# Expert tiles ordered by the token block of their first row, with the return of four blocks moved into the tile stage, on one Trainium2 core

**Trace summary.** One profiled execution on the slowest core, in us unless ns is written; L12 is line 12 of the kernel. 1 busy time (PEld: TensorE's weight loads), 2 busy tenths in 40 slices (PEclk: granted clock), 3 DMA queues, 4 the chain that ended last, 5 costly groups with the idle time before them and its releaser, 6 DMA issues.

```text
span 467.8 us, 9775 instructions
## 1 busy us (share of the span) xinstructions
PE 395.2 (84%) x2612; PEld 344.3 (74%) x2612; DVE 277.4 (59%) x1081; ACT 223.5 (48%) x529; POOL 242.3 (52%) x288
## 2 busy tenths in 40 slices
PE   7967999999999999999898925898887988869950
PEld 7846778878878687877787825798776877759950
DVE  1263666677777979677569346355344443415996
ACT  1045677756567576655365021255445463644210
POOL 1273777544677978776864723035464545552000
PEclk9578999999999999999799757699999999989986
DMA  7452546411222222213212210344444545224996
GB/s 198 127 126 91 178 142 186 147 57 49 64 84 84 76 90 87 66 44 127 74 50 61 89 41 14 101 137 138 132 139 117 150 122 159 89 73 126 298 298 222
DMA packets 33893, 54.44 MB, mean 116 GB/s; under 512 B 5646, under 2 KB 23825, under 8 KB 32818
## 3 DMA queue, kind: packets, MB, share of 16 engines
q1 hardware_dynamic: 26210, 38.32, 28.9%
q0 software_dynamic: 6144, 14.75, 9.5%
q10 hardware_dynamic: 1488, 0.75, 0.6%
HBM read 34.34 MB, written 20.51 MB: 117 GB/s over the span
## 4 chain that ended last, share of the span: by engine, by line
PE 46%; DVE 17%; issue 10%; another core or an unknown queue 7%; ACT 4%; SPq 3%; DMA 2%; POOL 1%; DVEq 0%; ACTq 0%; POOLq 0%
PE x2t_ps L1480 6%; PE ct_ps L1390 6%; PE s_ps L1339 5%; PE q_ps L1361 5%; PE o_ps L1406 3%; DVE x_sb L803 3%; PE x2t_ps L1274 3%; PE x2t_ps L1350 3%; DMA tile<-token_rows 2%; SPq L525 2%; PE tr_ps L1330 2%; PE s_ps L1274 2%; PE pt_ps L1379 1%; SPq L526 1%
## 5 line engine op out<-in xcount | busy, mean ns | idle before, releaser
L622 POOL DMA_INDIRECT expert_rows<-tile_out,row_to x64 | 62.9, 983 | 72.4 <-ACT tile_out L1202 59.5
L572 POOL DMA_INDIRECT token_rows<-send,send_rows x64 | 62.9, 983 | 20.7 <-issue 15.2
L589 POOL TENSOR_TENSOR rstd<-var_eps,minus_half 128x5 f32<-128x5 f32 x39 | 47.1, 1208 | 43.9 <-DVE var_eps L676 43.2
L597 POOL TENSOR_SCALAR ctx_norm<-ctx_raw,rstd,minus_mean_rstd 125x192 f32<-125x192 f32 x96 | 47.0, 502 | 23.4 <-issue 13.4
L1339 PE MATMUL s_ps<-ctx_norm_t,q_t 97*112 97x375 f32 x128 | 46.9, 489 | 3.0 <-ACT probs L1118 2.1
L1096 ACT ACTIVATE ctx_norm_t<-x2t_ps 97x750 f32<-97x750 f32 x32 | 25.5, 797 | 40.4 <-PE x2t_ps L1350 39.0
L1480 PE MATMUL x2t_ps<-gate_up_lo,tile_t_hi 128*128 x128 | 39.9, 312 | 5.4 <-issue 5.4
L1480 PE MATMUL x2t_ps<-gate_up_hi,tile_t_hi 128*128 x128 | 40.1, 313 | 4.3 <-issue 4.1
L1390 PE MATMUL ct_ps<-probs_t,ctx_norm 125*97 125x112 f32 x384 | 42.6, 261 | 0.0
L1390 PEld LDWEIGHTS ct_ps<-probs_t,ctx_norm 125*97 125x97 f32 x384 | 39.7, 166 | 0.0
L1480 PE MATMUL x2t_ps<-gate_up_hi,tile_t_lo 128*128 x128 | 36.6, 286 | 0.0
(11 more groups left out here) (256 smaller groups left out, 1105.7 us busy)
## 6 DMA issues: line engine op xcount, KB each, us to landing
ctx_raw<-in_ctx_in SPq DMA_DIRECT2D x32, 281.2 KB
tile<-token_rows SPq DMA_DIRECT2D x64, 129.0 KB
back<-expert_rows SPq DMA_DIRECT2D x8, 896.0 KB, 15.4
x_sb<-in_x SPq DMA_DIRECT2D x8, 448.0 KB, 6.9
out<-x_sb SPq DMA_DIRECT2D x8, 448.0 KB, 6.0
stage<-in_gate_up_t SPq DMA_DIRECT2D x8, 320.0 KB, 3.5
token_rows<-send SPq DMA_DIRECT2D x8, 129.0 KB, 3.4
token_rows<-send,send_rows POOLq DMA_INDIRECT x64
```

The source lines that it names most:

```text
L572: nc.gpsimd.indirect_dma_start(token_rows, bass.IndirectOffsetOnAxis(ap=SLOT[:, b, k:k + 1], axis=0), SEND[0:T, b % RING, :], None, bounds ...
L589: nc.gpsimd.tensor_tensor(RS[:, j, :], VE[:, j, :], HALF[:, :], ALU.pow).then_inc(rstd_ready, 1)
L597: nc.gpsimd.tensor_scalar(X2N[:, (i + 3) % 4, t, 0:DC], RAW[:, (i + 3) % 4, t, :], RS[0:KP, j, t:t + 1], NM[0:KP, j, t:t + 1], ALU.mult, A ...
L622: nc.gpsimd.indirect_dma_start(expert_rows, bass.IndirectOffsetOnAxis(ap=DEST[:, p % 4, k:k + 1], axis=0), YO[p % OUTS][:, k, :], None, bo ...
```

**Timings so far.**

| what | value |
|---|---|
| median of 3 runs | 466.13 us (463.69 to 467.12) |
| profiled execution, its own time | 469.73 us |
| its span in the profile | 467.8 us |
| PE busy | 395.2 us (84%) |
| DVE busy | 277.4 us (59%) |
| ACT busy | 223.5 us (48%) |
| POOL busy | 242.3 us (52%) |
| DMA | 54.44 MB, 117 GB/s over the span |

**Reference program.**

```
x = x + xattn(layernorm(x), ctx)            # ctx: (32, 375, 192)
xf = layernorm(x).reshape(-1, 256)
scores = sigmoid(xf @ gate_w.T + lb_bias)   # (3584, 8)
topw, topi = top_k(scores, 2); topw /= topw.sum(-1) + 1e-8
out = 0
for e in range(8):
    m = topi == e; sel = m.any(-1)
    wmean = (topw * m).sum() / max(m.sum(), 1)
    y = (silu(xf @ gate[e].T) * (xf @ up[e].T)) @ down[e].T      # 128 hidden units
    out = out + where(sel[:, None], y * wmean, 0)
out = out + shared_mlp(xf)
return x + out
```

**Change tried.** Each tile now belongs to the block in which its first row lies. The plan sorts tiles by that block, then by expert. All rows of block n are thus complete once the tiles of blocks 0 to n are done, and their number has a bound that doesn't depend on the data (14, 21, 28, 35, ... tiles, at most 63). The sync queue issues the fetches of blocks 0 to 3 behind the loads of pairs 18, 22, 25 and 29, and the store of block 0 behind that of pair 28. VectorE adds them in quarters in the tile stage, one in each step from 20 to 35. The returned data has three buffers instead of eight. In blocks 4 to 7 the returned rows are added before the shared part instead of after it. The last pair has one tile, so 63 tiles are computed. The two gate products of block 4 are issued between the last steps of the tile stage. The last block is stored in two halves. The plan's new part runs once for blocks 0 to 5 in attention step 32 and once for the last two blocks.

```diff
     PAIRS = NT // 2
+    MOST = (2 * R + E * (TILE - 1)) // TILE
...
         BACK = [over(*b)[0] for b in
                 (("ctx_raw", "back0", [T, GROUP, 2, D]),
-                 ("gate_up_hi", "back1", [T, GROUP, 2, D], F32, shared_part),
-                 ("gate_up_hi", "back2", [T, GROUP, 2, D], F32, shared_part + half_back),
-                 ("gate_up_lo", "back3", [T, GROUP, 2, D], F32, shared_part),
-                 ("send", "back4", [T, GROUP, 2, D]),
-                 ("send", "back5", [T, GROUP, 2, D], F32, half_back),
-                 ("x_norm", "back6", [T, GROUP, 2, D]),
-                 ("x_norm", "back7", [T, GROUP, 2, D], F32, half_back))]
+                 ("xn_t_all", "back1", [T, GROUP, 2, D]),
+                 ("xn_t_all", "back2", [T, GROUP, 2, D], F32, 4 * B * T))]
+
+
+        def tiles_through(n):
+            return min((2 * BLOCK * (n + 1) + E * (TILE - 1)) // TILE, MOST)
+
+        def pairs_through(n):
+            return -(-tiles_through(n) // 2)
+
+        def width(p):
+            return min(2, MOST - 2 * p)
...
+        def sent_of(j, pairs):
+            return sum(16 * width(p) for p in range(j, pairs, OUTS))
+
+        def loaded(p):
+            return sum(16 * width(q) for q in range(p % 4, p + 1, 4))
+
+
+        FETCH_AT = {18: 0, 22: 1, 25: 2, 29: 3}
+        STORE_AT = {28: 0}
+        ADD_AT = {20 + 4 * n + k: (n, k) for n in range(4) for k in range(4)}
+
+
+        RETURNED_AT = {n: [n] for n in range(FIRST, NB)}
...
             def load(p):
                 need(sp, tt_done, p - 3)
                 need(sp, destf_ready, p - 3)
-                for k in range(2):
+                for k in range(width(p)):
                     row = sp.value_load(TROW[0:1, 2 * p + k:2 * p + k + 1], min_val=0, max_val=E * R - TILE)
                     sp.dma_start(XT[:, p % 4, k, :], token_rows[bass.ds(row, TILE), :])\
                         .then_inc(tile_full[p % 4], 16)
 
+            back = expert_rows.rearrange("(t b w) d -> t b w d", w=2, t=T)
+
+            def fetch(n):
+                for j in range(OUTS):
+                    sp.wait_ge(ty_sent[j], sent_of(j, pairs_through(n)))
+                if n == 0:
+                    sp.wait_ge(dlo_ready, 2)
+                    sp.wait_ge(xhi_ready, FIRST + 2)
+                    sp.wait_ge(xlo_ready, FIRST + 2)
+                need(sp, added, 4 * (n - len(BACK) + 1))
+                sp.dma_start(BACK[n % len(BACK)][:, :, :, :], back[:, GROUP * n:GROUP * (n + 1), :, :])\
+                    .then_inc(returned[n], 16)
+
+            def store(n, half, halves):
+                if n < FIRST:
+                    sp.wait_ge(added, 4 * (n + 1))
+                else:
+                    sp.wait_ge(fin_ready, 2 * n + 2 * (half + 1) // halves)
+                size = GROUP // halves
+                rows = slice(GROUP * n + size * half, GROUP * n + size * (half + 1))
+                sp.dma_start(out_rows[:, rows, :], X[:, rows, :]).then_inc(stored, 16)
+
             for p in range(PAIRS):
                 load(p)
-
+                if p in FETCH_AT:
+                    fetch(FETCH_AT[p])
+                if p in STORE_AT:
+                    store(STORE_AT[p], 0, 1)
+            for n in range(NB):
+                if n not in FETCH_AT.values():
+                    fetch(n)
+                if n - 3 not in STORE_AT.values() and n >= 3:
+                    store(n - 3, 0, 1)
+            for n in range(NB - 3, NB - 1):
+                store(n, 0, 1)
+            store(NB - 1, 0, 2)
+            store(NB - 1, 1, 2)
             for j in range(OUTS):
-                sp.wait_ge(ty_sent[j], 32 * PAIRS // OUTS)
-            sp.wait_ge(dest_ready, PAIRS)
-            back = expert_rows.rearrange("(t b w) d -> t b w d", w=2, t=T)
-
-            def fetch(n):
-                sp.dma_start(BACK[n][:, :, :, :], back[:, GROUP * n:GROUP * (n + 1), :, :]).then_inc(returned[n], 16)
-
-            def store(n):
-                sp.wait_ge(added, 2 * (n + 1))
-                rows = slice(GROUP * n, GROUP * (n + 1))
-                sp.dma_start(out_rows[:, rows, :], X[:, rows, :]).then_inc(stored, 16)
-
-            for n in range(NB):
-                fetch(n)
-            for n in range(NB):
-                store(n)
-            sp.wait_ge(stored, 16 * NB)
+                sp.wait_ge(ty_sent[j], sent_of(j, PAIRS))
+            sp.wait_ge(stored, 16 * (NB + 1))
...
             def finish(n):
                 dve.wait_ge(d_done, n + 1)
+                if n >= FIRST:
+                    dve.wait_ge(added, 4 * (n + 1))
                 for j in range(2):
                     rows = slice(GROUP * n + 2 * j, GROUP * n + 2 * j + 2)
                     nc.vector.tensor_tensor(X[:, rows, :], d_ps[j][0:T, :].rearrange("p (a d) -> p a d", d=D),
                                             X[:, rows, :], ALU.add).then_inc(fin_ready, 1)
 
-            def add_returned(n):
-                dve.wait_ge(fin_ready, 2 * (n + 1))
+
+            def add_returned(n, k):
                 dve.wait_ge(returned[n], 16)
-                rows = slice(GROUP * n, GROUP * (n + 1))
-                for w in range(2):
-                    need(dve, added, 2 * n + w)
-                    nc.vector.tensor_tensor(X[:, rows, :], BACK[n][:, :, w, :], X[:, rows, :], ALU.add)\
-                        .then_inc(added, 1)
+                if n < FIRST:
+                    dve.wait_ge(fin_ready, 2 * (n + 1))
+                j, w = k % 2, k // 2
+                if w:
+                    dve.wait_ge(added, 4 * n + j + 1)
+                here = slice(2 * j, 2 * j + 2)
+                rows = slice(GROUP * n + 2 * j, GROUP * n + 2 * j + 2)
+                nc.vector.tensor_tensor(X[:, rows, :], BACK[n % len(BACK)][:, here, w, :], X[:, rows, :], ALU.add)\
+                    .then_inc(added, 1)
+
+
+            def stages(a, b, k):
+                at = 9 * k
+                dve.wait_ge(off_ready, b)
+                dve.wait_ge(base_ready, 1)
+                w = slice(a + 1 if a else 0, b + 1)
+                blk = slice(a, b)
+                nc.vector.tensor_scalar(WHOLE[:, w, :], NEXT[:, w, :], (TILE - 1) / 2, ROUNDED, ALU.add, ALU.add)\
+                    .then_inc(staged, 1)
+                dve.wait_ge(staged, at + 1)
+                nc.vector.tensor_scalar(WHOLE[:, w, :], WHOLE[:, w, :], -ROUNDED, 1.0 / TILE, ALU.add, ALU.mult)\
+                    .then_inc(staged, 1)
+                dve.wait_ge(staged, at + 2)
+                nc.vector.tensor_tensor(NEW[:, blk, :], WHOLE[:, a + 1:b + 1, :], WHOLE[:, blk, :], ALU.subtract)\
+                    .then_inc(staged, 1)
+                nc.vector.tensor_reduce(ALL_AHEAD[:, blk], WHOLE[:, blk, :], AX.X, ALU.add).then_inc(staged, 1)
+                dve.wait_ge(staged, at + 3)
+                nc.vector.tensor_tensor(TCB[:, 0:b - a, :, :],
+                                        BEFORE[0:T, :, :].unsqueeze(1).broadcast_to([T, b - a, E, E]),
+                                        NEW[:, blk, :].unsqueeze(2).broadcast_to([T, b - a, E, E]), ALU.mult)\
+                    .then_inc(staged, 1)
+                dve.wait_ge(staged, at + 5)
+                nc.vector.tensor_reduce(AHEAD_OF[:, blk, :], TCB[:, 0:b - a, :, :], AX.X, ALU.add).then_inc(staged, 1)
+                dve.wait_ge(staged, at + 6)
+                nc.vector.tensor_tensor(AHEAD_OF[:, blk, :], AHEAD_OF[:, blk, :],
+                                        ALL_AHEAD[:, blk].unsqueeze(2).broadcast_to([T, b - a, E]), ALU.add)\
+                    .then_inc(staged, 1)
+                dve.wait_ge(staged, at + 7)
+                nc.vector.tensor_tensor(STAGE_END[:, blk, :], AHEAD_OF[:, blk, :], NEW[:, blk, :], ALU.add)\
+                    .then_inc(staged, 1)
+                nc.vector.tensor_tensor(OF[:, 0, blk, :], AHEAD_OF[:, blk, :], WHOLE[:, blk, :], ALU.subtract)\
+                    .then_inc(staged, 1)
...
+                if i == 32:
+                    stages(0, NB - 2, 0)
...
+            stages(NB - 2, NB, 1)
+            nc.vector.scalar_tensor_tensor(out=OF[:, 1, :, :],
+                                           in0=NEXT[:, NB, :].unsqueeze(1).broadcast_to([T, NB, E]),
+                                           scalar=-float(TILE),
+                                           in1=NEXT[:, 0, :].unsqueeze(1).broadcast_to([T, NB, E]),
+                                           op0=ALU.add, op1=ALU.max).then_inc(of_ready, 1)
+            place_of_tile = PLACE[0:NT, 0:1]
+            dve.wait_ge(fixed, 2)
+            dve.wait_ge(lg_done, B // 2)
+            dve.wait_ge(staged, 18)
+            nc.vector.tensor_scalar(PAST[:, :, :], STAGE_END[0:NT, :, :], place_of_tile, None, ALU.is_le)\
+                .then_inc(plan, 1)
+            dve.wait_ge(plan, 1)
+            nc.vector.tensor_reduce(TX[:, :], PAST[:, :, :].rearrange("p n e -> p (n e)"), AX.X, ALU.add)\
+                .then_inc(plan, 1)
+            dve.wait_ge(plan, 2)
```

(130 more changed lines are left out.)

75 lines of the change are left out of this document (38 added, 37 removed).

**Estimate beforehand.** VectorE was taken to bound the end before, TensorE after: four blocks end at 448.6 us; less 2.5 and 1.9, plus 3, 1, 1.3 and 3.65, a span near 453 against 467.8. Predicted 452 us, 8 in 10 between 446 and 460.

**Effect.** New time over old: 0.981, so faster.

The changed kernel took 456.05 us (median of 10 runs, 454.22 to 459.24), the kernel before 466.02 us in the same session: ratio 0.981, 95% interval 0.977 to 0.985. In some executions the core shows a lower granted clock and takes a little longer; the ratios and intervals leave those out and the medians don't, so the gain is 9.0 us by the ratio and 10.0 us by the medians. The prediction was 452 us, with 446 to 460 as its range.

What follows compares the result with a forecast made beforehand.

Steps and rivals of the forecast that it cites:

- VectorE bounds the end: After the tile stage: VectorE's adds of returned blocks, about 1.24 us each, stand in runs of 5.10, 10.33 and 2.48 us.
- TensorE should set the end: After the change, behind the tile stage: TensorE's shared blocks, 7.7 us each, set the end; four end at 448.6 us.
- VectorE keeps up: In the shared blocks at the end: VectorE's own work is near 7 us a block against TensorE's 7.7 us.
- The tile stage: From 295.70 to about 417.6 us: TensorE's, 17.0 of 20 us busy, with VectorE idle for over half of the time.
- The 1.9 us for one tile less: In the tile stage: one tile of 64 fewer saves 122/64 = 1.9 us.
- The 3 us given back: In the tile stage: fetches and adds disturb loads, scatters and short steps, at a cost of 3 us.
- The feared case: In the tile stage: shared queue and adds make all 32 pairs 0.75 us longer (24 us), time about 473 us.
- the tail: Behind the tile stage: four blocks of 7.7 us, 1 us for bubbles, 1.3 us closing additions, 3.65 us last store.
- Closing additions and store: At the very end: two closing additions of 1.3 us together and the last store, 3.65 us, mostly latency.
- The plan's extra work: Before the tile stage: counted as nothing, hidden by ScalarE's 14.2 us wait for a DMA.
- The early gate products: In the drain of the tile stage: two gate groups move into holes, saving 2.5 us.

**Why the prediction was right in direction and 4 us too low.**

The main cause of the gain: the return of the expert rows, fetches and additions together, was taken off the end. With the return alone put back into the changed kernel it took 463.2 us, against 456.05 us for the whole change and 466.0 us before (9.0 us of gain by the ratio, 10.0 by the medians), so 7.1 us of the gain are its work. The new tile order, one tile less and the early gate products without it gave 1.6 to 2.8 us, within the uncertainty.

**"VectorE bounds the end" was half of it.** The prediction took VectorE's additions as the one limit behind the tile stage. The profile showed VectorE in unbroken runs of additions there, and that was right. But the DMA engines were as full in the same stretch of the kernel before (window, its length in us, busy time of TensorE, of its weight loads, of VectorE, ScalarE and GpSimd, granted clock, DMA share, GB/s):

```profile
434.00:438.00 4.00, 4.00 (x27) 3.79 (x26) 3.32 (x5) 0.67 (x2) 0.00 (x0) 1.00 1.01 293
442.00:446.00 4.00, 4.00 (x29) 3.81 (x28) 3.80 (x4) 0.00 (x0) 0.00 (x0) 1.00 1.09 311
450.00:454.00 4.00, 3.76 (x23) 3.76 (x24) 3.80 (x5) 0.00 (x0) 0.00 (x0) 0.72 0.98 281
```

The share is 0.98 to 1.09 all the way from 430 to 458 us: 11 MB of fetches and stores at some 290 GB/s come to close to 40 us. With half of VectorE's additions left out of the kernel before the gain was 3.1 us by the ratio (3.7 by the medians), with half of the fetched bytes left out there was none, with both 7.5 us. So two limits of nearly equal length lay over each other. The forecast named one, and would have been wrong for a change that moved the additions only. That this change moves the fetches with them saved the sum; the prediction didn't see the second limit, so this part is luck.

**"TensorE should set the end" held.** After the change the chain from 416.3 to 449.3 us is TensorE's, with one gap, and VectorE waits for it. VectorE keeps up, as foreseen: it is busy 26 of the 36 us after 418 us, where it had 35.6 of 50 us behind the tile stage before.

**The tile stage: forecast 125.3 us, measured 126.5 us.** The forecast was 124.2 us as before, less 1.9 us for one tile of 64, plus 3 us given back for the early fetches and additions, with the two early gate products of the shared part as free.

- The 1.9 us for one tile less can't be seen. The stage takes 123.3 to 124.2 us in the four traces with 64 tiles, and 124.1 us in the one with 63 tiles, two gate products and the old return. No run changed the number of tiles alone.
- The gate products were not quite free: the stage took 126.5 us with them and 125.6 us with them put behind it, one trace each.

The 3 us given back were about right: with the return put back to the end the changed kernel's stage had 124.1 us, so the early fetches and additions cost 2.4 us. The feared case, 24 us more for all pairs together, did not come. Leaving out the early additions changed the time by 1.0 us, within its spread, so they are mostly hidden in VectorE's idle time, and most of the cost is then likely the fetches', which was not tried alone. The traces speak for it: TensorE waits 13.9 us for tile loads in this stage, and 13.9 and 17.5 us in the two other kernels that fetch early, against 7.8 to 10.3 us in the five that don't; VectorE's computing of scatter rows waits 7.0 to 10.6 us for earlier scatters in the three, against 0 to 3.5 us in the five. The Trainium skill, "DMA: Bandwidth & Descriptors", section "Queues, rings and completion order", says that the sync engine's DMAs go through one ring on each DMA engine and are taken from it in order. By that a tile load waits behind an 896 KB fetch; the longer waits for loads agree, though no run here tested the ring itself. A second way stands in the changed kernel's chain of waits:

```profile
386.87 3.75 DMA expert_rows<-tile_out,row_to
...
393.04 3.64 DMA tile<-token_rows
396.86 0.66 PE ct_ps L1562 x4
```

The fetch of block 3 is issued at 390.64 us, after the sync queue has waited 4.9 us for the scatters it needs, and the next tile loads stand behind it in the queue's program, so they are issued late. How much of the 2.4 us comes by either way wasn't measured.

**The term that was mis-sized most is the tail.** The forecast for the stretch from the last tile to the end was four blocks, 31.0 us together, less 2.5 us for the early gate products, plus 1 us of gaps, 1.3 us of closing additions and 3.65 us for the store: 34.4 us. It measured 37.5 us. Its parts:

- The two up products of block 4 and the group after them were priced at the 1.23 us that such a group costs at the full clock. They took 2.24, 2.24 and 1.59 us, 2.4 us more. TensorE had been idle for 3.61 us before, and the granted clock was 0.50 (1.2 instead of 2.4 GHz) from 416 to 421 us. The Trainium skill, "TensorE: Matmul & The Clock Gate", section "Part 1: The HAM clock gate (the "warmup" mystery)", says that the array's clock is at half rate after idling and that activity releases it; the trace agrees.
- The gap between the last two blocks' down products was 1.9 us instead of 1.
- Closing additions and store took 4.5 us instead of 4.95.

34.4 + 2.4 + 0.9 - 0.45 = 37.3 us. Together with the 1.2 us of the tile stage that is the 4 us by which 452 us was missed. These are single traces, and the first part varies: after a hole of 2.65 us in the kernel with the return put back, one group took 2.24 us and the next were back near 1.24 us.

**Three smaller steps.** The sum gave a span near 453 us, and 453.8 us was measured; that is chance, since it started from a profiled execution that reached its first tile at 293.5 us, where the other traces reach it at 287.5 to 290.6 us. The plan's extra work was counted as nothing, and that held: the traces with the new plan reach the first tile at 287.5 to 289.9 us, those with the old one, but for the late one, at 288.1 to 290.6 us. The reason given for it, a wait of ScalarE of 14.2 us for a DMA, isn't what the profile lists: it puts that wait down to "remote", which names no DMA, so what ends it is open.

**The early gate products filled one hole of the drain and not the other.** The prediction let both groups, 2.5 us, go into holes. With the two groups put behind the tile stage TensorE had holes of 3.28 and 2.56 us in the drain; with them ahead it has one of 3.61 us. They run at 408.4 and 410.5 us, directly behind tile work, and the remaining idle comes after them. VectorE's timeline of the changed kernel shows what TensorE waits for:

```profile
408.58 0.42 DVE L1094 TENSOR_TENSOR tile_hidden_t_lo<-tr_ps,tile_hidden_t_hi 128x256 fp32r<-128x256 f32 x1 [0.56 <-ACT tile_hidden_t_hi L1283]
413.90 0.16 DVE L1123 TENSOR_TENSOR row_to<-row_to_f,tile_skip 128x1 int32<-128x1 f32 x1 [4.90 <-DMA expert_rows<-tile_out,row_to]
414.01 0.69 DVE L858 TENSOR_TENSOR x_sb<-back,x_sb 112x512 f32<-112x512 f32 x1
414.62 0.28 DVE L1094 TENSOR_TENSOR tile_hidden_t_lo<-q_ps,tile_hidden_t_hi 128x128 fp32r<-128x128 f32 x1
```

An address computation of 0.16 us waits 4.90 us for a scatter to land. In program order it stands, with one addition, ahead of the short subtraction that the last tile's down products need. What the early place of the gate products is worth was measured by putting them behind the drain: 459.8 us, 3.7 us more by the medians and 2.2 by the ratios, which were taken in different sessions. There three of the first four groups of block 4 meet the low clock (2.58, 2.24 and 1.84 us). A version with this address computation moved behind the subtraction was not tried.

**What to carry to other kernels.**

When an engine's unbroken run at the end looks like the limit, read the DMA share of the same stretch. If it is also near 1, work must leave both, and taking away either alone buys little (here 3 to 4 us and nothing, against 7.5 us for both). Additions that wait for data can go into the idle time of an earlier stage almost free (10.9 us of them cost about 1 us here), if the order of the work makes part of the data complete early. Behind a hole of some microseconds in TensorE's work, allow for the low clock in the price of the next groups, 2.24 instead of 1.23 us here, and look at more than one trace: three groups cost 2.4 us more behind one hole, one group 1.0 us more behind another, and behind a hole of 3.28 us the clock stayed full.

**What the runs showed of the hardware.**

- VectorE's addition of two f32 operands took 0.682 us for 512 elements per partition and 1.224 us for 1024: from the two, 1.06 ns an element and some 0.14 us fixed. Cutting 16 additions into 32 comes to 2.2 us more work in all (32 x 0.682 against 16 x 1.224 us).
- With fetches and stores alone in flight, the kernel before moved 262 to 385 GB/s in windows of 4 us from 430 to 458 us, at DMA shares of 0.98 to 1.09. The highest value, 385 GB/s from 454 to 458 us, stands late, when the fetches were done or nearly so.
- A fetch of 896 KB landed after 5.2 to 5.5 us in the changed kernel, where at least 5 us lie between two fetches, and after 5.6 to 25.7 us (median 15.4) in the kernel before, where eight were issued in a row.
- TensorE's granted clock was 0.50 after a hole of 3.61 us, although GpSimd was busy (3.83 of 5 us) and the DMA share was 0.56 in that stretch: their work did not keep it up. It was also 0.50 after holes of 2.65 us (the changed kernel with its return put back) and 2.84 us (the kernel before), and 1.00 after holes of 1.31 and 1.90 us in the changed kernel and of 3.28 us in the one with the gate products behind the tile stage. So the length of the hole doesn't tell it alone. The stretch at 0.50 lasted 2.7 us after the hole of 2.65 us and 5.9 us after that of 3.61 us.
